# A decoder layer on one core: cross scores ahead of the self values, split keys and queries earlier on ScalarE, the self queries' low part later on VectorE

## The chip, the cores and the metric

One core of a Trainium2 chip runs the whole program. The metric is the time of one execution on the device in microseconds. A launch of this kernel takes 2206.82 us as the median of three runs (2197.82 to 2212.38).

## The reference

The input is x (4 sequences of 512 tokens by 256) and a context (4 by 512 by 192). Three sublayers follow each other, each added to its input and normalised over the 256 features.

- **Self attention** with 16 heads of 64. Of each row of 512 scores only those stay that reach the 51st largest (a tenth of 512); the softmax is over these, and the values pass a relu.
- **Cross attention** with 16 heads of 64 over the context, a plain softmax.
- **A mixture of 8 experts**, the best two for each token, each a gated silu of width 256.

```
dots = q @ k.T * 256 ** -0.5                 # self: scale of the full width
thresh = top_k(dots, 51)[-1];  p = softmax(where(dots >= thresh, dots, -max))
out = p @ relu(v)
sim = q2 @ k2.T * 64 ** -0.5;  out2 = softmax(sim) @ v2   # cross: q2 from x1, k2 and v2 from the context
```

## The kernel before, in words

Every engine runs its own program, written out by hand in its own order; semaphores tie the programs together. The work is cut into **groups**: one group is one half of a pair of heads over one sequence, four tiles of 128 by 512 scores (two query blocks for each of the two heads of a pair). There are 64 self groups and 64 cross groups. A loop over stages p from -1 to 104 (in the code `for p in range(-1, LAST + GROUPS)`, once in the program of each engine) works on self groups p, p-1, p-2, p-3 and p-4 in different steps of their lives, and on cross groups c = p - 25 and c - 1. So stages up to 24 hold self groups alone, stages 25 to 63 both, and stages from 67 to 88 cross groups alone; the experts follow. In the trace these stretches lie at about 57 to 504, 504 to 1615 and 1615 to 1985 us.

A self group is born as scores on TensorE (`self_scores`, two halves of two tiles), copied from PSUM by ScalarE (`copy_scores`, L846); VectorE finds the top 8 (`top`, L1041); GpSimd and ScalarE find a cut by counting in three rounds of four (`count`, L854 and L858); VectorE searches the 16 values below the cut (`next_below`, L1050 to L1061, two halves of two tiles) and picks the 51st (`pick`). GpSimd judges the pick (`judge`), TensorE sums the judgement over the rows (L679) in the bank in which self values are weighed, and VectorE reads it (`read_ok`). ScalarE takes the exponential (`exp_self`), VectorE masks it (`mask`, L1099), TensorE turns it (`turn_self`, L583), ScalarE copies the turned tile (`copy_turned_self`, L883), TensorE weighs the values (`weigh_values` into `os_ps`, L591).

A cross group is: scores (`cross_scores`, two halves), the row maxima on VectorE straight from PSUM (`maxima`, L1108), the exponential on ScalarE (`exp_cross`, L877), turning (`turn_cross`), copying (`copy_turned_cross`, L889), weighing (into `ox_ps`). Self and cross scores share the two score banks `sc`, so cross scores wait until ScalarE has copied the self scores of the same half, and self scores until the exponentials of the cross scores before them.

Each pair of heads needs projections. For a self pair they are in odd stages (`m` in the code): queries into `bank_a`, keys into `bank_b`, values into `bank_a` again (`project_v`). For a cross pair they are in even stages (`k`): values, keys, queries. To keep precision, queries and keys are split: ScalarE rounds the high part (`qs_high`, `ks_high`, `kx_high`, `qx_high`), VectorE computes the rest (`rest_of_q` L1113, `rest_of_k` L1118). The self values' projection waits until VectorE has read the queries' bank. Cross scores of a new pair wait for both rests. The context has 192 rows, so the second half of a cross projection contracts over 64 rows, the first over 128; for a self projection both contract over 128.

The inverse sums of a finished pair are spread over partitions by TensorE (`spread_inverse`, L601, in odd stages: self into `bank_b`, cross into `bank_a`) and copied by ScalarE (L925, L930). In half of the 16 stages of a sequence an output tile is made by eight matmuls on TensorE (L742), and VectorE adds and measures it (`add_rows`, L1133).

The order around the change, before: TensorE runs in a stage the sum of the judgement, the first half of the self scores, a turned cross half, the weighing of the self values, the two spreads (odd stages), the first half of the cross scores, the first half of turned self tiles, then projections, the weighing of the cross values, an output tile, and the second halves. ScalarE ends a stage with two third-round counts, the cross exponentials, two copies of turned tiles, two more counts, in even stages the high parts of the cross keys and queries, and the next self exponentials. VectorE, in odd stages, computes the low part of the self queries ahead of the second half of the search.

Of the kernel before, what the change touches and what calls it, by code (L numbers as in the profile page):

```python
# [15 lines left out]
P = 128  # L16
# [7 lines left out]
def decoder_kernel(nc, xT, x, ctxT, w_self, wo_self, bo_self, w_cross, wo_cross, bo_cross,  # L24
# [8 lines left out]
    NT = T // P  # L33
    TP = 2 * NT
# [14 lines left out]
    NG = B * GROUPS  # L49
# [16 lines left out]
    SCALE = {"self": float(D) ** -0.5, "cross": float(DH) ** -0.5}  # L66
# [5 lines left out]
    with ExitStack() as ctx:  # L72
# [175 lines left out]
        def after(eng, semaphore, value):  # L248

            if value > 0:  # L250
                eng.wait_ge(semaphore, value)

        def upto(value, most):

            return max(0, min(value, most))
# [47 lines left out]
        def outs_before(p):  # L303

            return sum(out_tile(q) is not None for q in range(p))
# [251 lines left out]
        def _(pe):  # L557
# [4 lines left out]

            def project_v(w, in0, in1, rows):

                for c in range(NT):
                    tok = slice(c * P, (c + 1) * P)
                    nc.tensor.matmul(bank_a[:, tok], in0[:, tok], w[:, 2, 0, :], start=True, stop=False)  # L567
                    last = nc.tensor.matmul(bank_a[:, tok], in1[:, tok], w[0:rows, 2, 1, :], start=False, stop=True)  # L568
                return last

            def scores(q_high, q_low, k_high, k_low, i, ready):
# [14 lines left out]
            def weigh_values(bank, v, tiles, half):  # L586


                for c in range(NT):
                    for h in range(2):  # L590
                        last = nc.tensor.matmul(bank[h * DH:(h + 1) * DH, half * 2 * P:(half + 1) * 2 * P],  # L591
                                                v[:, c, h * DH:(h + 1) * DH], tiles[:, h, c, :],
                                                start=(c == 0), stop=(c == NT - 1))
                return last
# [21 lines left out]
            def cross_scores(p, half):  # L616

                c = cross_group(p)
                if c is None:
                    return  # L620
                if half == 0 and c % 2 == 0:
                    pe.wait_ge(qkx_ready, c + 2)
                pe.wait_ge(ss_copied, upto(GT * p + 2 + 2 * half, GT * NG))
                after(pe, px_ready, 4 * c + 2 * half)
                scores(qx_high, qx_low, kx_high, kx_low, 2 * (c % 2) + half, sx_ready)
# [46 lines left out]
            for p in range(-1, LAST + GROUPS):  # L672
# [6 lines left out]
                    nc.tensor.matmul(ok_ps, ones_col[:], row_ok[:], start=True, stop=True).then_inc(ok_summed, 1)  # L679
                self_scores(p, 0)  # L680
                turn_cross(p, 2 * c - 1)
                if weigh is not None:
                    for h in range(2):
                        pe.wait_ge(turned_s[h], 2 * (weigh + 1))
                    pe.wait_ge(vs_copied, weigh // 2 + 1)
                    after(pe, ok_read, 2 * upto(p - 2, NG))
                    if weigh % 2 == 0:
                        after(pe, os_ready, weigh // 2)
                    weigh_values(os_ps, vs_sb[:, weigh // 2 % 3], ps_T, weigh % 2).then_inc(pvs_done, 1)
                n = spread_self(p)  # L690
                if n is not None:

# [6 lines left out]
                if n is not None:  # L699
# [2 lines left out]
                    after(pe, vs_copied, pairs_before(p))  # L702
                    pe.wait_ge(qkx_ready, 2 * crossed_before(p))
                    spread_inverse(bank_a, invx[:, n % 2]).then_inc(invx_spread, 1)
                cross_scores(p, 0)
                turn_self(p, 0)
                m, k = self_pair(p), cross_pair(p)
                if m is not None:
# [132 lines left out]
        def _(act):  # L841
# [60 lines left out]
            for p in range(-1, LAST + GROUPS):  # L902
                c = p - SHIFT
                new, cut, old, soon = self_group(p, 0), self_group(p, 1), self_group(p, 3), self_group(p, 2)
                m, k = self_pair(p), cross_pair(p)
                crossing, before = cross_group(p), cross_group(p, 1)
                if new is not None:
                    copy_scores(new, 0)
                    copy_scores(new, 1)
                if before is not None:  # L910
                    copy_turned_cross(2 * before + 1)
                n = self_pair(p - 1)
                if n is not None:

                    act.wait_ge(vs_proj, n + 1)
                    after(act, pvs_done, 2 * (n - 2))
                    nc.scalar.activation(vs_sb[:, n % 3].rearrange("p c d -> p (c d)"), bank_a[:], ACT.Relu).then_inc(vs_copied, 1)
                if cut is not None:
                    count(cut, 0, 0)
                    count(cut, 0, 1)  # L920
                n = spread_self(p)
                if n is not None:
                    act.wait_ge(invs_spread, n + 1)
                    after(act, os_ready, n)
                    nc.scalar.copy(invs_wide[:], bank_b[:]).then_inc(invs_copied, 1)  # L925
                n = spread_cross(p)
                if n is not None:
                    act.wait_ge(invx_spread, n + 1)
                    after(act, ox_ready, n)
                    nc.scalar.copy(invx_wide[:], bank_a[:]).then_inc(invx_copied, 1)  # L930
                if cut is not None:
                    count(cut, 0, 2)
                    count(cut, 0, 3)
                if crossing is not None:
                    exp_cross(2 * crossing, 0)
                    exp_cross(2 * crossing, 1)
                if old is not None:
                    exp_self(old, 2)
                    exp_self(old, 3)
                    copy_turned_self(old, 0)  # L940
                    copy_turned_self(old, 1)
                if k is not None:

                    act.wait_ge(vx_proj, k + 1)
                    after(act, pvx_done, 2 * (k - 1))
                    nc.scalar.copy(vx_sb[:, k % 2].rearrange("p c d -> p (c d)"), bank_a[:]).then_inc(vx_copied, 1)
                if new is not None:
                    copy_scores(new, 2)
                    copy_scores(new, 3)
                if m is not None:  # L950

                    act.wait_ge(qs_proj, m + 1)
                    after(act, ss_ready, TP * m)
                    nc.scalar.copy(qs_high[:], bank_a[:]).then_inc(qs_high_ready, 1)
                if cut is not None:
                    for i in range(GT):
                        count(cut, 1, i)
                if crossing is not None:
                    copy_turned_cross(2 * crossing)
                b = turning(p)  # L960
                if b is not None:

                    act.wait_ge(nt_ready, b + 1)
                    after(act, qx_proj, PAIRS * b)
                    for q in range(DC):
                        nc.scalar.copy(x1_T[:, q, :], pt[q][:]).then_inc(nt_copied, 1)
                if m is not None:

                    act.wait_ge(ks_proj, m + 1)
                    nc.scalar.mul(ks_high[:], bank_b[:], SCALE["self"]).then_inc(ks_high_ready, 1)  # L970
                if cut is not None:
                    count(cut, 2, 0)
                    count(cut, 2, 1)
                if crossing is not None:
                    exp_cross(2 * crossing + 1, 0)
                    exp_cross(2 * crossing + 1, 1)
                if old is not None:
                    copy_turned_self(old, 2)
                    copy_turned_self(old, 3)
                if cut is not None:  # L980
                    count(cut, 2, 2)
                    count(cut, 2, 3)
                if k is not None:

                    act.wait_ge(kx_proj, k + 1)
                    after(act, sx_ready, TP * k)
                    nc.scalar.mul(kx_high[:], bank_b[:], SCALE["cross"]).then_inc(kx_high_ready, 1)
                    act.wait_ge(qx_proj, k + 1)
                    nc.scalar.copy(qx_high[:], bank_a[:]).then_inc(qx_high_ready, 1)
                if soon is not None:  # L990
                    exp_self(soon, 0)
                    exp_self(soon, 1)
                b = p - SORT
                if 0 <= b < B - 1:
                    copy_x2(b)
                if p == SORT + B - 1:
                    route_exp(0, 0, EARLY)
# [26 lines left out]
        def _(dve):  # L1024
# [278 lines left out]
            for p in range(-1, LAST + GROUPS):  # L1303
# [35 lines left out]
                tile = out_tile(p)  # L1339
                if tile is not None:  # L1340
                    add_rows(tile, outs_before(p))
                if m is not None:
                    rest_of_q(bank_a, qs_low, qs_high, qks_ready, qs_high_ready, m + 1)
                if low is not None:
                    next_below(low, 2)
                    pick(low)
                if tile is not None and tile[2] == NT - 1:
                    normalise_rows(tile, outs_before(p))
# [133 lines left out]
```

## Time and profile before

| | |
|---|---|
| median of three runs | 2206.82 us (2197.82 to 2212.38) |
| the profiled execution | 2213.82 us, span 2212.1 us from the first to the last instruction |
| busy share of the span | TensorE 74%, VectorE 67%, ScalarE 66%, GpSimd 15% |
| mean granted clock of TensorE | 0.863 of 2.4 GHz |
| self groups alone, 57 to 504 us | 446.7 us |
| both kinds of groups, 504 to 1615 us | 1111.1 us |
| cross groups alone, 1615 to 1985 us | 370.2 us |
| experts, from 1985 us | 227 us |

The busy shares are means over stretches that are limited by different things, so they say little about one change; the table of the stretches is the first thing to look at. TensorE's busy time is modelled from pipelined records. A granted clock of 1.0 is 2.4 GHz, and 0.5 is 1.2 GHz. An idle time in a row stands in square brackets with what ended it.

### The profile page before, as it was taken

To read this page: it belongs to the slowest core of one execution; us is meant where nothing else is said; L and a number is where in the kernel's file an instruction comes from. 1 tells how busy PE (TensorE), PEld (TensorE's weight loads), DVE (VectorE), ACT (ScalarE), POOL (GpSimd) and SP (SyncE) were. 2 spreads that over 40 slices of the span, in tenths; PEclk is the share of its full clock that TensorE was granted. 3 is DMA by queue.
4 is the path that set the end of the run, shared out by engine and by line. 5 is a ranking of instruction groups with operands and counts; after the bars stand their busy time and mean duration, and the time that the engine had idled before them with its cause. 6 is when DMAs were issued, how large, how long until landed. Compare 5 with 4: busy or idle time off the path is not lost.

```text
span 2212.1 us, 35274 instructions
## 1 busy us (share of the span) xinstructions
PE 1640.0 (74%) x9612; PEld 1090.3 (49%) x9612; DVE 1491.1 (67%) x3681; ACT 1468.7 (66%) x3672; POOL 327.8 (15%) x1060
## 2 busy tenths in 40 slices
PE   3655656667888888788787887887688888683992
PEld 2433334444555555555455554554455556453881
DVE  3878988887878878677788777777743232523335
ACT  5888887778888878777788777778543434330220
POOL 1121211111111111111111111112100000211006
PEclk8777777789899999899899998998789898886996
DMA  3000000000000000000000000000000152101234
GB/s 98 13 11 9 25 9 13 11 20 20 16 25 18 16 16 25 23 16 16 32 18 19 16 26 22 16 11 18 8 11 20 46 196 78 48 23 38 86 96 133
DMA packets 60558, 75.26 MB, mean 34 GB/s; under 512 B 5760, under 2 KB 53376, under 8 KB 60032
## 3 DMA queue, kind: packets, MB, share of 16 engines
q1 hardware_dynamic: 57216, 63.99, 9.4%
q0 software_dynamic: 3072, 8.39, 1.2%
q8 instruction: 81, 1.33, 0.2%
q14 instruction: 189, 1.55, 0.2%
HBM read 51.39 MB, written 20.97 MB: 33 GB/s over the span
## 4 chain that ended last, share of the span: by engine, by line
PE 39%; issue 26%; DVE 23%; ACT 6%; POOL 3%; DVEq 2%; DMA 1%; POOLq 0%; SPq 0%; ACTq 0%
PE sc L577 7%; PE os_ps L591 5%; PE pt L583 5%; PE bank_b L742 4%; DVE next L1061 4%; PE ox_ps L591 3%; DVE below L1050 3%; DVE neg_max L1108 3%; DVE ps_sb L1099 2%; PE sc L826 2%; PE bank_a L568 2%; PE bank_a L567 2%; POOL y_pick L540 1%; DVE below L1058 1%; PE bank_a L601 1%
## 5 line engine op out<-in xcount | busy, mean ns | idle before, releaser
L854 ACT ACTIVATE side_unused<-s_sb,neg_cut 128x512 bf16<-128x512 f32 x512 | 366.2, 736 | 0.0
L1108 DVE TENSOR_REDUCE neg_max<-sc 128x1 f32<-128x512 f32 x256 | 164.4, 684 | 219.0 <-PE sc L577 218.9
L877 ACT ACTIVATE px_sb<-sc,neg_max 128x512 f32<-128x512 f32 x256 | 174.6, 692 | 206.6 <-DVE neg_max L1108 206.6
L1099 DVE SCALAR_TENSOR_TENSOR ps_sb<-s_sb,found,ps_sb 128x512 f32<-128x512 f32 x256 | 181.6, 746 | 121.6 <-issue 89.7
L846 ACT ACTIVATE s_sb<-sc 128x512 f32<-128x512 f32 x256 | 151.2, 602 | 140.3 <-PE sc L577 140.2
L583 PE MATMUL pt<-ident,ps_sb 128*128 128x128 f32 x1024 | 152.2, 292 | 99.7 <-ACT px_T L889 51.2
L591 PE MATMUL os_ps<-ps_T,vs_sb 128*64 128x256 f32 x1024 | 183.7, 521 | 37.5 <-DVE rows_ok L1080 37.5
L858 ACT ACTIVATE side<-s_sb,neg_cut 128x512 bf16<-128x512 f32 x256 | 183.8, 726 | 22.4 <-POOL neg_cut L446 22.4
L583 PEld LDWEIGHTS pt<-ident,ps_sb 128*128 128x128 f32 x1024 | 117.2, 148 | 158.7 <-issue 92.2
L583 PE MATMUL pt<-ident,px_sb 128*128 128x128 f32 x1024 | 167.2, 312 | 36.2 <-ACT px_sb L877 34.8
L889 ACT COPY px_T<-pt 128x512 f32<-128x512 f32 x256 | 139.6, 601 | 73.3 <-PE pt L583 71.9
L442 POOL TENSOR_SCALAR p_tmp<-sides 128x4 f32<-128x4 f32 x128 | 37.0, 289 | 932.8 <-ACT side_unused L854 932.8
L583 PEld LDWEIGHTS pt<-ident,px_sb 128*128 128x128 f32 x1024 | 130.3, 159 | 89.8 <-ACT px_sb L877 51.0
L867 ACT ACTIVATE ps_sb<-s_sb,neg_top 128x512 f32<-128x512 f32 x256 | 172.2, 733 | 0.0
L1058 DVE MATCH_REPLACE8 below<-next,below 128x512 f32<-128x512 f32 x256 | 171.0, 675 | 0.0
L1041 DVE MAX8 top<-s_sb 128x8 f32<-128x512 f32 x256 | 164.2, 681 | 9.6 <-ACT s_sb L846 7.0
L679 PE MATMUL os_ps<-row_ok,ones_col 128*1 128x4 f32 x128 | 12.3, 167 | 210.6 <-POOL row_ok L476 210.0
L1050 DVE SCALAR_TENSOR_TENSOR below<-side,s_sb 128x512 f32<-128x512 bf16 x256 | 165.1, 682 | 0.0
L1055 DVE MAX8 next<-below 128x8 f32<-128x512 f32 x256 | 164.1, 682 | 0.0
L1061 DVE MAX8 next<-below 128x8 f32<-128x512 f32 x256 | 163.4, 679 | 0.0
L591 PEld LDWEIGHTS os_ps<-ps_T,vs_sb 128*64 128x64 f32 x1024 | 96.9, 190 | 115.6 <-issue 105.1
L883 ACT COPY ps_T<-pt 128x512 f32<-128x512 f32 x256 | 137.5, 597 | 3.5 <-PE pt L583 3.5
(227 smaller groups left out, 3467.4 us busy)
## 6 DMA issues: line engine op xcount, KB each, us to landing
ws_pair<-w_self SPq DMA_DIRECT2D x96, 128.0 KB, 2.0
wx_pair<-w_cross SPq DMA_DIRECT2D x96, 128.0 KB, 2.0
x_pages<-blank SPq DMA_DIRECT2D x2, 2944.0 KB, 15.6
x_page<-x_pages SPq DMA_DIRECT2D x23, 256.0 KB, 2.8
y_rows<-y_page SPq DMA_DIRECT2D x23, 256.0 KB, 2.1
w_gu<-w_gate_up SPq DMA_DIRECT2D x8, 512.0 KB, 5.0
x_T<-xT SPq DMA_DIRECT2D x4, 512.0 KB, 4.1
x_res<-x SPq DMA_DIRECT2D x4, 512.0 KB, 4.1
```

The source lines that it names most:

```text
L583: last = nc.tensor.transpose(bank[:, c * P:(c + 1) * P], probs_tile[:, c * P:(c + 1) * P], ident[:])
L591: last = nc.tensor.matmul(bank[h * DH:(h + 1) * DH, half * 2 * P:(half + 1) * 2 * P], v[:, c, h * DH:(h + 1) * DH], tiles[:, h, c, :], sta ...
L854: ins = nc.scalar.activation(side_unused[:, i, :], s_sb[:, j, i, :], ACT.Sign, bias=neg_cut[:, j, c, i:i + 1], scale=1.0, accum_out=sides[ ...
L858: ins = nc.scalar.activation(side[:, j % 2, i, :], s_sb[:, j, i, :], ACT.Sign, bias=neg_cut[:, j, c, i:i + 1], scale=1.0, accum_out=sides[ ...
L867: nc.scalar.activation(ps_sb[:, i, :], s_sb[:, g % RING, i, :], ACT.Exp, bias=neg_top[:, g % RING, i:i + 1], scale=1.0).then_inc(exp_ready, 1)
L877: nc.scalar.activation(px_sb[:, k, :], sc[h][:], ACT.Exp, bias=neg_max[:, k:k + 1], scale=1.0, accum_out=sumx[:, pair % 2, at:at + 1]).the ...
L1041: nc.vector.max(top8[:, g % RING, i, :], s_sb[:, g % RING, i, :]).then_inc(top_ready, 1)
L1050: nc.vector.scalar_tensor_tensor(out=below[:, i % 2, :], in0=side[:, j % 2, i, :], scalar=-CUT, in1=s_sb[:, j, i, :], op0=ALU.mult, op1=AL ...
L1058: nc.vector.match_replace(below[:, i % 2, :], next16[:, i, 0:8], below[:, i % 2, :], TAKEN).then_inc(below_step, 1)
L1061: nc.vector.max(next16[:, i, 8:16], below[:, i % 2, :]).then_inc(below_step, 1)
L1099: nc.vector.scalar_tensor_tensor(out=ps_sb[:, i, :], in0=s_sb[:, g % RING, i, :], scalar=found[:, g % RING, 1, i:i + 1], in1=ps_sb[:, i, : ...
L1108: nc.vector.tensor_reduce(neg_max[:, k:k + 1], sc[h][:], AX.X, ALU.max, negate=True).then_inc(max_ready, 1)
```

## The change

Four moves, none of which adds or removes an instruction.

1. TensorE: `cross_scores(p, 0)` and the two spreads now stand ahead of the weighing of the self values, the scores first.
2. TensorE: `project_v` runs its four matmuls over the first part of the contraction, then the four over the second, where it alternated. The flag that opens the bank stands on the first matmul, the one that closes it on the last.
3. ScalarE, even stages: `kx_high` stands ahead of the second cross exponentials, `qx_high` right behind the copies of the turned tiles; the last two counts come behind both.
4. VectorE, odd stages: the second half of the search (`next_below(low, 2)`) comes ahead of `rest_of_q`.

The hunks stand in the order of the list: TensorE, ScalarE, VectorE; conditions on one line with their bodies are shortened.

```diff
 def project_v(w, in0, in1, rows):
-    for c in range(NT):
-        tok = slice(c * P, (c + 1) * P)
-        nc.tensor.matmul(bank_a[:, tok], in0[:, tok], w[:, 2, 0, :], start=True, stop=False)
-        last = nc.tensor.matmul(bank_a[:, tok], in1[:, tok], w[0:rows, 2, 1, :], start=False, stop=True)
+    for part, source in enumerate((in0, in1)):
+        for c in range(NT):
+            tok = slice(c * P, (c + 1) * P)
+            last = nc.tensor.matmul(bank_a[:, tok], source[:, tok], w[0:(P, rows)[part], 2, part, :], start=(part == 0 and c == 0), stop=(part == 1 and c == NT - 1))
...
     self_scores(p, 0)
     turn_cross(p, 2 * c - 1)
+    cross_scores(p, 0)
+    n = spread_self(p)
...
+    n = spread_cross(p)
...
     if weigh is not None:
...
-    n = spread_self(p)
...
-    n = spread_cross(p)
...
-    cross_scores(p, 0)
     turn_self(p, 0)
...
     if cut is not None: count(cut, 2, 0); count(cut, 2, 1)
+    if k is not None:
+        act.wait_ge(kx_proj, k + 1)
+        after(act, sx_ready, TP * k)
+        nc.scalar.mul(kx_high[:], bank_b[:], SCALE["cross"]).then_inc(kx_high_ready, 1)
     if crossing is not None: exp_cross(2 * crossing + 1, 0); exp_cross(2 * crossing + 1, 1)
     if old is not None: copy_turned_self(old, 2); copy_turned_self(old, 3)
+    if k is not None:
+        act.wait_ge(qx_proj, k + 1)
+        nc.scalar.copy(qx_high[:], bank_a[:]).then_inc(qx_high_ready, 1)
     if cut is not None: count(cut, 2, 2); count(cut, 2, 3)
-    if k is not None:
...
-        nc.scalar.mul(kx_high[:], bank_b[:], SCALE["cross"]).then_inc(kx_high_ready, 1)
...
-        nc.scalar.copy(qx_high[:], bank_a[:]).then_inc(qx_high_ready, 1)
...
+    if low is not None: next_below(low, 2)
     if m is not None: rest_of_q(bank_a, qs_low, qs_high, qks_ready, qs_high_ready, m + 1)
-    if low is not None: next_below(low, 2); pick(low)
+    if low is not None: pick(low)
```

## Rows read from the trace of the kernel before

**Rows 1.** Page, chain that ended last: shares of the span by engine.
```profile
PE 39%; issue 26%; DVE 23%; ACT 6%; POOL 3%; DVEq 2%; DMA 1%; POOLq 0%; SPq 0%; ACTq 0%
```

**Rows 2.** Windows of three stretches: length, busy us (instructions) per engine, clock, DMA.
```profile
57.00:503.70 446.70, 276.59 (x1516) 171.90 (x1516) 381.19 (x985) 361.06 (x925) 82.33 (x338) 0.77 0.05 14
503.70:1614.80 1111.10, 879.65 (x5508) 574.31 (x5507) 876.61 (x2127) 885.68 (x2250) 160.45 (x609) 0.91 0.06 19
1614.80:1985.00 370.20, 313.12 (x1790) 203.31 (x1791) 118.23 (x275) 152.06 (x346) 33.60 (x33) 0.87 0.19 63
```

**Rows 3.** Waits, 503 to 1614 us: engine, line <- releaser: total us, times, longest.
```profile
DVE neg_max L1108 <- PE sc L577: 58.6, 36, 6.9
DVE kx_low L1118 <- ACT kx_high L987: 57.7, 21, 4.8
```

**Rows 4.** Timeline of PE (start us, us, instruction): two values projections, ends.
```profile
1114.85 0.39 PE L567 MATMUL bank_a<-ws_pair,x_T 128*128 128x128 f32 x2
...
1116.41 0.39 PE L568 MATMUL bank_a<-ws_pair,x_T 128*128 128x128 f32 x2
...
1127.51 0.39 PE L567 MATMUL bank_a<-wx_pair,ctx_T 128*128 128x128 f32 x2
...
1130.32 0.49 PE L568 MATMUL bank_a<-wx_pair,ctx_T 64*128 64x128 f32 x2
```

**Rows 5.** Timeline of ACT, two consecutive stages without output tiles.
```profile
1108.72 0.60 ACT L846 ACTIVATE s_sb<-sc 128x512 f32<-128x512 f32 x1 [0.89 <-PE sc L577]
...
1141.04 0.69 ACT L877 ACTIVATE px_sb<-sc,neg_max 128x512 f32<-128x512 f32 x1 [0.88 <-DVE neg_max L1108]
...
1142.38 1.07 ACT L883 COPY ps_T<-pt 128x512 f32<-128x512 f32 x2
...
1144.74 0.61 ACT L987 ACTIVATE kx_high<-bank_b 128x512 fp32r<-128x512 f32 x1
...
1146.92 0.62 ACT L846 ACTIVATE s_sb<-sc 128x512 f32<-128x512 f32 x1
```

**Rows 6.** Timeline of PE, the same stages.
```profile
1097.02 3.50 PE L591 MATMUL os_ps<-ps_T,vs_sb 128*64 128x256 f32 x16 [1.44 <-DVE rows_ok L1080]
1100.34 1.06 PE L601 MATMUL bank_b<-ident,invs 128*64 128x128 f32 x16
...
1102.20 0.50 PE L577 MATMUL sc<-kx_high,qx_low 64*128 64x512 f32 x2
...
1143.52 1.09 PE L583 MATMUL pt<-ident,px_sb 128*128 128x128 f32 x8
```

**Rows 7.** Timeline of DVE, the same stages.
```profile
1103.18 1.29 DVE L1108 TENSOR_REDUCE neg_max<-sc 128x1 f32<-128x512 f32 x2 [2.29 <-PE sc L577]
...
1145.38 0.69 DVE L1118 SCALAR_TENSOR_TENSOR kx_low<-bank_b,kx_high 128x512 fp32r<-128x512 f32 x1 [2.59 <-ACT kx_high L987]
```

**Rows 8.** Windows: the two stages as one stretch, columns as in rows 2.
```profile
1096.80:1146.80 50.00, 40.27 (x260) 25.72 (x260) 40.99 (x102) 44.11 (x113) 6.90 (x30) 0.93 0.06 17
```

**Rows 9.** Timeline, a stage with an output tile.
```profile
990.89 3.72 PE L742 MATMUL bank_b<-wo_x,ox_T 128*128 128x256 f32 x16
...
994.65 0.42 DVE L1133 TENSOR_TENSOR y_sb<-bank_b,x_res 128x256 f32<-128x256 f32 x1
...
997.32 0.69 DVE L1113 TENSOR_TENSOR qs_low<-bank_a,qs_high 128x512 fp32r<-128x512 f32 x1 [1.50 <-ACT qs_high L954]
```

**Rows 10.** Timeline, a stage with self groups alone.
```profile
384.47 0.69 DVE L1113 TENSOR_TENSOR qs_low<-bank_a,qs_high 128x512 fp32r<-128x512 f32 x1
...
392.49 0.19 PE L679 MATMUL os_ps<-row_ok,ones_col 128*1 128x4 f32 x2 [5.23 <-POOL row_ok L476]
```

**Rows 11.** Waits, 1614 to 1985 us.
```profile
DVE neg_max L1108 <- PE sc L577: 160.3, 43, 15.2
```

**Rows 12.** Timeline, two stages with cross groups alone.
```profile
1764.75 0.68 DVE L1113 TENSOR_TENSOR qx_low<-bank_a,qx_high 128x512 fp32r<-128x512 f32 x1
...
1766.61 0.50 PE L577 MATMUL sc<-kx_high,qx_low 64*128 64x512 f32 x2
```

More of the change, by code:

```diff
@@ L681, in _ @@
                 turn_cross(p, 2 * c - 1)
[L682 to L689, printed above, removed]
+                cross_scores(p, 0)
                 n = spread_self(p)
@@ L704, in _ @@
                     spread_inverse(bank_a, invx[:, n % 2]).then_inc(invx_spread, 1)
-                cross_scores(p, 0)
+                if weigh is not None:
+                    for h in range(2):
+                        pe.wait_ge(turned_s[h], 2 * (weigh + 1))
+                    pe.wait_ge(vs_copied, weigh // 2 + 1)
+                    after(pe, ok_read, 2 * upto(p - 2, NG))
+                    if weigh % 2 == 0:
+                        after(pe, os_ready, weigh // 2)
+                    weigh_values(os_ps, vs_sb[:, weigh // 2 % 3], ps_T, weigh % 2).then_inc(pvs_done, 1)
                 turn_self(p, 0)
@@ L982, in _ @@
                     count(cut, 2, 3)
-                if k is not None:
-                    act.wait_ge(kx_proj, k + 1)
-                    after(act, sx_ready, TP * k)
-                    nc.scalar.mul(kx_high[:], bank_b[:], SCALE["cross"]).then_inc(kx_high_ready, 1)
-                    act.wait_ge(qx_proj, k + 1)
-                    nc.scalar.copy(qx_high[:], bank_a[:]).then_inc(qx_high_ready, 1)
                 if soon is not None:
@@ L1341, in _ @@
                     add_rows(tile, outs_before(p))
+                if low is not None:
+                    next_below(low, 2)
                 if m is not None:
@@ L1344, in _ @@
                 if low is not None:
-                    next_below(low, 2)
                     pick(low)
```

## The prediction

> **What bounds the kernel now.** The page's chain of waits comes first: no engine holds it, TensorE has 39%, VectorE 23%, and 26% is issue time [rows 1]. So I cut the span at the three kinds of stages [rows 2]. With self groups alone VectorE is busy 381 of 447 us and sets the pace. With cross groups alone it is TensorE, 313 of 370 us, and VectorE waits 160 us there for its scores [rows 11]. Between them, for 1111 us, TensorE, VectorE and ScalarE are each busy 877 to 886 us: every engine waits a fifth of the time, each for another. There the list of waits tells what VectorE waits for: 58.6 us for cross scores, 57.7 us for the high part of the cross keys, 21 times, so 2.75 us each [rows 3]. The change aims at both.
>
> I took two consecutive stages without an output tile as the sample: 50.0 us long, with ScalarE busy for 44.1, VectorE 41.0, TensorE 40.3 [rows 8]. No reordering can bring this pair under 44.1 us.
>
> **The values projection.** A cross projection lasts from 1127.51 to 1130.32 + 0.49 = 1130.81: 3.30 us. The self projection, with the same matmuls but 128 rows in both parts, takes 1114.85 to 1116.80: 1.95 us [rows 4]. Even the cross projection's 128-row matmuls stand twice as far apart, so it is the alternation between 64 and 128 rows that costs, not the 64 rows. After the change there is one such turn in place of seven, and I take 1.95 us: a gain of 1.35 us, between 0 (if something else slows it) and 1.35, since 64 rows have no reason to beat 128. The self projection gains nothing. The Trainium skill says in TensorEngine Tiling, Key Properties, that a change of tiling mode drains TensorE; the rows agree, and by that rule too the cross projection falls to the self one's time.
> Where TensorE sets the pace, with cross groups alone, 11 of the 32 cross projections remain: 11 x 1.35 = 15 us.
>
> **ScalarE's order, even stages.** The keys' high part runs at 1144.74, behind two exponentials, two copies and two counts; ScalarE had idled 0.88 us ahead of the exponentials [rows 5]. The 0.61 us of work now fits into that gap. VectorE's 2.59 us of waiting [rows 7] ends. The queries' high part follows the copies at 1142.38 + 1.07 = 1143.45 instead of 1145.35: VectorE is done with both low parts 1.9 us earlier. ScalarE itself gains only about 0.45 us: counts, exponentials and the copies of the next self scores (1146.92) are the same work behind.
>
> **Cross scores in front, odd stages.** Now VectorE computes both low parts until about 1146.7 and reads the flag, and weighing starts near 1147.0; scores come 1102.20 - 1097.02 = 5.2 us behind its start [rows 6]. After, they wait for ScalarE's two copies, which end near 1148.1 (1146.92 and twice 0.6), less 0.45: they start 4.5 us earlier. VectorE's 2.29 us [rows 7] are gone, and with the 1.9 us above it is some 4 us earlier.
> The price is on TensorE. It finishes turning at 1143.52 + 1.09 = 1144.6 and then has nothing until 1147.65: 3 us idle, where the weighing began after a wait of 1.44 [rows 6]. Everything behind it in the queue (turned self tiles, query projection, cross values, second self scores) starts about 0.6 us later than now in an odd stage. In an even stage, where the weighing filled that gap without a wait, it is 3 us later, less 1.35 of the projection. ScalarE already waits 0.89 us for those second self scores [rows 5], so it is what is late next. The two spreads move with the scores and are also needed earlier by ScalarE: nothing added.
> After an idle stretch TensorE has run at half clock: the weighing took 3.50 us there, and the spread behind it, at full clock again, about 0.9 [rows 6]. So two bounds for the pair, followed through both stages with these durations. At full clock ScalarE bounds it, 44.1 + 1.6 us of waits left = 45.7, a gain of 4.3. With half clock after every idle stretch ScalarE waits 4.4 us for TensorE: 48.5, a gain of 1.5. The pair's granted clock was 0.93 [rows 8]; as the idle stretches grow I take 2.6, below the middle.
>
> **VectorE's order, odd stages.** With cross groups present, the self queries' high part would come too late for a VectorE that is 4 us earlier (it waited 1.50 us for it already in a stage with an output tile [rows 9]); behind the search it costs nothing, and the self values' projection, which waits for it, falls into the time in which TensorE waits for the judgement. With self groups alone it is a loss: the low part runs at 384.47 with no wait, and would move behind 5 us of search, to end near 390.1. The projection starts there, after TensorE has idled, at half clock: 3.9 us, to 394.0, while the sum of the judgement runs at 392.49 now, after an idle time of 5.23 [rows 10]. It is queued behind the projection; VectorE waits up to 1.2 us for it. 11 such stages: 13 us at most, nothing at least; I take 8, near the bad end because the clock is 0.77 there [rows 2]. SP's loads of the next weights wait for the projections too, a stage ahead of their use; GpSimd's queue is not passed.
>
> **Stages with an output tile.** The tile takes 3.72 us on TensorE, and VectorE adds it without a wait [rows 9]. A VectorE that is early, with TensorE's tail late, just waits here. Followed through such a pair: -1 to +1.2 us. I take 0.3.
>
> **Cross groups alone.** The low part of the queries ends at 1764.75 + 0.68 = 1765.43, and the scores start at 1766.61, as a spread stands between [rows 12]. After, they follow directly, and 0.7 us sooner because the keys' part is out of the way; the spread then fills time. TensorE's work behind gains 0.7 us, less than the scores, because its own time binds.
>
> **The sum.** Both kinds: of 20 pairs 10 are plain (2.6 each), 2 also turn x1 (1 each), 8 have output tiles (0.3 each): 30 us. Cross alone: 11 x (1.35 + 0.7) = 22 us. Self alone: 8 us lost. Together 44 us off 2213.8 us, which was the profiled execution (span 2212.1): 2169.8. That execution was 7.0 us above the median of 2206.8, so I predict **2163 us**.
>
> **Rivals.** A change of 1% (22 us) is about what a measurement can tell from none.
> - *TensorE stays at full clock* (17%): 10 x 4.3 + 2 x 2 + 8 x 1.2 = 57, cross 22, nothing lost: 79 us, **2128**. For it: the pair's clock of 0.93. Against: longer idle stretches.
> - *Hidden anyway* (17%): ScalarE, at 44.1 of 50 us, and the output tiles take back what VectorE gains; what stays is 15 us of projections less 8: **2200**. For it: ScalarE's copies barely move (0.45 us).
> - *Slower, by TensorE's empty wait* (10%): cross scores now hold TensorE's queue for ScalarE's copies, and the weighing that filled the time runs behind, at half clock, each stage. A pair then loses twice 1.75 us (3.50 against half of it), 0.6 and 3 - 1.35, and gains 2.75 from the keys: 3 us x 20 = 60, and 8, less 22: **2253**. It decides where ScalarE waits for second self scores by over 2.75 us more a pair. For it: 3.50 at 1097.02 [rows 6]; against: the clock average of 0.91 over the stretch [rows 2] in spite of waits. The Trainium skill (TensorE: Matmul & The Clock Gate, Why this matters for your kernels) warns of this, that idle gaps between bursts bring the clock back to its lower level. The rows show such a slow burst, so by that rule this rival holds.
> - *The alternation isn't what slows the cross projection* (6%): 15 us with cross groups alone and some 8 (20 pairs x 0.4) before go: **2186**. Against it: the spacing of the 128-row matmuls [rows 4].
>
> **Chances and range.** My forecast has the remaining 50%, with an own range of 2135 to 2192. Faster by over 1% (under 2184.7): 43 of my 50, 17, 3 of the 6: 63%. Within 1%: 7, 16 of 17, 3, 2 of the 10: 28%. Slower: 8 and 1: 9%. The range 2115 to 2208 takes in the full clock's case and the hidden one, and leaves out the slower one and a tenth at its edges.
>
> **What would show it.** Right: a cross projection near 2 us; the wait of the cross keys' low part near zero; first maxima in stages with both kinds without a wait, and TensorE idle some 3 us ahead of cross scores; a wait of VectorE for output tiles that grows; VectorE reading the judgement late with self groups alone. The stretch of both kinds near 1080 us, cross alone near 348, self alone near 455. Wrong: second self scores that keep ScalarE waiting over 2 us in most plain stages (the slower case), a clock under 0.88 there, or ScalarE above 95% busy in plain pairs (the full gain).

## The result and the profile after

The changed kernel takes 2170.53 us (median of four runs, 2166.13 to 2173.14), the kernel before 2207.37 beside it: a ratio of 0.9836, with a 95% interval of 0.9804 to 0.9868. That is 37 us between the medians; the profiled executions, one of each kernel, show 2212.1 - 2170.6 = 41.5 us between their spans. 2163 us was predicted, in a range of 2115 to 2208. The total is near the forecast, but two of its three terms are not, so the stretches come first. The windows of the changed kernel, cut at the same work as in [rows 2] (length, busy us and instructions per engine, granted clock, DMA; the last row is the experts):

```profile
57.00:509.50 452.50, 280.04 (x1520) 187.01 (x1518) 381.27 (x984) 360.26 (x924) 79.61 (x334) 0.74 0.05 14
509.50:1608.50 1099.00, 865.05 (x5498) 571.08 (x5498) 867.53 (x2124) 884.30 (x2250) 139.48 (x606) 0.90 0.07 19
1608.50:1943.00 334.50, 281.84 (x1796) 191.38 (x1797) 119.08 (x277) 152.96 (x347) 34.20 (x37) 0.92 0.21 70
1943.00:2170.00 227.00, 147.37 (x711) 127.88 (x710) 94.06 (x252) 39.96 (x72) 44.99 (x45) 0.83 0.28 86
```

| stretch | before | after | moved | predicted |
|---|---|---|---|---|
| self groups alone | 446.7 | 452.5 | +5.8 | +8 |
| both kinds | 1111.1 | 1099.0 | -12.1 | -30 |
| cross groups alone | 370.2 | 334.5 | -35.7 | -22 |

With cross groups alone the clock rose from 0.87 to 0.92 and TensorE was busy for 31 us less. With both kinds, where the change was to earn most, little came. The list of waits of that stretch, 512 to 1615 us (engine, line <- releaser: total us, times, longest):

```profile
ACT s_sb L846 <- PE sc L577: 119.1, 38, 5.7
DVE ps_sb L1101 <- ACT ps_sb L867: 70.2, 43, 3.7
DVE y_sb L1135 <- PE bank_b L742: 59.1, 16, 4.6
PE sc L577 <- issue: 54.3, 19, 3.2
PE sc L577 <- ACT s_sb L846: 46.6, 21, 3.5
DVE neg_max L1110 <- PE sc L577: 29.8, 23, 9.0
DVE qx_low L1115 <- ACT qx_high L988: 25.6, 20, 2.3
```

Over the same work before, 508 to 1621 us, ScalarE's wait for second self scores and VectorE's for the output tiles were:

```profile
ACT s_sb L846 <- PE sc L577: 87.9, 36, 5.7
...
DVE y_sb L1133 <- PE bank_b L742: 15.5, 9, 1.9
```

VectorE's two targets went as planned: the wait for cross scores fell from 58.6 to 29.8, and of the wait for the cross keys' high part, 57.7 us [rows 3] and 52.9 over the same work, 2.3 are left, with 25.6 for that of the queries in its place. But TensorE now stands idle ahead of the cross scores for 54.3 + 46.6 = 101 us, 40 times. Both entries are one wait: each time the scores start within 0.15 us of the end of ScalarE's second copy, also where the profile names no releaser (issue). One plain pair of stages (without an output tile), TensorE (start us, us, instruction, idle time before it and its releaser):

```profile
1143.11 1.09 PE L583 MATMUL pt<-ident,px_sb 128*128 128x128 f32 x8
1147.42 0.50 PE L577 MATMUL sc<-kx_high,qx_low 64*128 64x512 f32 x2 [3.21 <-issue]
...
1172.79 0.79 PE L577 MATMUL sc<-kx_high,qx_low 64*128 64x512 f32 x2 [2.67 <-ACT s_sb L846]
...
1174.36 2.86 PE L591 MATMUL os_ps<-ps_T,vs_sb 128*64 128x256 f32 x16
1177.14 1.09 PE L583 MATMUL pt<-ident,ps_sb 128*128 128x128 f32 x8
1178.07 2.14 PE L568 MATMUL bank_a<-wx_pair,ctx_T 128*128 128x128 f32 x16
```

and the end of ScalarE's copies of the first self scores in the first stage, its copies of the second ones in both, VectorE's low parts and first maxima, and the mask behind:

```profile
1147.09 0.23 ACT L846 ACTIVATION_READ_ACCUMULATOR s_sb<-sc 128x1 f32 x1
...
1159.23 0.60 ACT L846 ACTIVATE s_sb<-sc 128x512 f32<-128x512 f32 x1 [2.25 <-PE sc L577]
...
1183.02 0.60 ACT L846 ACTIVATE s_sb<-sc 128x512 f32<-128x512 f32 x1 [2.02 <-PE sc L577]
...
1140.79 0.69 DVE L1120 SCALAR_TENSOR_TENSOR kx_low<-bank_b,kx_high 128x512 fp32r<-128x512 f32 x1 [0.86 <-ACT kx_high L978]
...
1143.57 0.69 DVE L1115 TENSOR_TENSOR qx_low<-bank_a,qx_high 128x512 fp32r<-128x512 f32 x1 [2.09 <-ACT qx_high L988]
...
1148.38 1.29 DVE L1110 TENSOR_REDUCE neg_max<-sc 128x1 f32<-128x512 f32 x2
...
1171.00 0.75 DVE L1101 SCALAR_TENSOR_TENSOR ps_sb<-s_sb,found,ps_sb 128x512 f32<-128x512 f32 x1 [3.31 <-ACT ps_sb L867]
```

In the first of these stages the first maxima come without a wait, as foretold; in the second they wait 0.82 us. But TensorE waits 3.21 and 2.67 us, the first time until ScalarE's copy ends at 1147.09 + 0.23 = 1147.32. It runs scores and weighing behind the second wait at the lower clock (0.79 us in place of 0.50; the weighing in 2.86, where the cross values' weighing with as many matmuls takes 1.95; the granted clock from 1172.7 to 1177.2 us is 0.62), and its second self scores keep ScalarE waiting for 2.25 and 2.02 us. What VectorE won at the first maxima it loses in part at the mask, here 3.31 us behind a late ScalarE: the mask's waits over the stretch (for ScalarE and issue together) grew from 75.0 to 92.9 us.

### The profile page after: what moved, and what is told of

Its sections match the earlier page's. It is cut to its first block, busy times and chain, and to the rows that moved or that the text cites. A ratio compares the mean times of both kernels' runs of the same rounds, so it can differ in the third digit from the quotient of the medians.

```text
span 2170.6 us, 35274 instructions
## 1 busy us (share of the span) xinstructions
PE 1598.1 (74%) x9612; PEld 1090.1 (50%) x9612; DVE 1483.2 (68%) x3681; ACT 1467.6 (68%) x3672; POOL 305.4 (14%) x1060
## 4 chain that ended last, share of the span: by engine, by line
PE 43%; issue 23%; ACT 15%; DVE 13%; POOL 4%; DVEq 1%; DMA 1%; POOLq 0%; ACTq 0%; SPq 0%
PE sc L577 8%; PE pt L583 5%; ACT side_unused L854 5%; PE ox_ps L591 4%; PE bank_b L742 4%; PE os_ps L591 4%; PE bank_a L568 4%; ACT s_sb L846 2%; ACT side L858 2%; DVE ps_sb L1101 2%; PE bank_b L601 2%; DVE next L1063 2%; PE sc L826 2%; PE bank_a L601 2%; DVE below L1052 2%
## 5 line engine op out<-in xcount | busy, mean ns | idle before, releaser
L583 PE MATMUL pt<-ident,ps_sb 128*128 128x128 f32 x1024 | 156.8, 298 | 116.1 <-DVE ps_sb L1101 65.3
L858 ACT ACTIVATE side<-s_sb,neg_cut 128x512 bf16<-128x512 f32 x256 | 184.2, 730 | 21.7 <-POOL neg_cut L446 21.6
L583 PE MATMUL pt<-ident,px_sb 128*128 128x128 f32 x1024 | 153.8, 295 | 36.2 <-ACT px_sb L877 36.0
L577 PE MATMUL sc<-kx_high,qx_low 64*128 64x512 f32 x256 | 99.2, 606 | 106.3 <-issue 54.3
L442 POOL TENSOR_SCALAR p_tmp<-sides 128x4 f32<-128x4 f32 x128 | 28.0, 219 | 1030.3 <-ACT side_unused L854 1030.3
L583 PEld LDWEIGHTS pt<-ident,px_sb 128*128 128x128 f32 x1024 | 120.3, 150 | 88.1 <-ACT px_sb L877 51.3
L591 PE MATMUL os_ps<-ps_T,vs_sb 128*64 128x256 f32 x1024 | 150.2, 445 | 0.0
L591 PE MATMUL ox_ps<-px_T,vx_sb 128*64 128x256 f32 x1024 | 127.5, 392 | 0.0
```

Of the source, the lines that this page charges most:

```text
L577: ins = nc.tensor.matmul(sc[h][:], queries[rows, cols], keys[rows, :], start=(m == 0), stop=(m == 2))
L583: last = nc.tensor.transpose(bank[:, c * P:(c + 1) * P], probs_tile[:, c * P:(c + 1) * P], ident[:])
L858: ins = nc.scalar.activation(side[:, j % 2, i, :], s_sb[:, j, i, :], ACT.Sign, bias=neg_cut[:, j, c, i:i + 1], scale=1.0, accum_out=sides[ ...
```

## The experiments

In the table, parts 1 to 4 are the four moves of the change. Each experiment was timed in four or five executions beside the kernel before, so the ratios compare and not the medians. For the stretches in this table all profiles are cut at the same work: at the top 8 of self group 25, and at the first row maxima of cross groups 41 and 63 (the first has the start of the program in it, the last the experts). A stretch comes from one profile of each kernel. Executions of one kernel lie 3 to 15 us apart, and the profiled one of the kernel before, at 2213.8 us, is 6 us above its median; so gains by stretches come out some us larger than by the ratios, and a few us in them tell nothing.

| kernel | ratio (95%) | self | both | cross | rest |
|---|---|---|---|---|---|
| before | 1 | 508.0 | 1113.4 | 347.2 | 243.5 |
| after | 0.9836 (0.9804 to 0.9868) | 512.5 | 1102.6 | 311.1 | 244.4 |
| V: part 2 alone | 0.9837 (0.9823 to 0.9851) | 506.3 | 1103.1 | 315.5 | 244.9 |
| S: part 3 alone | 0.9771 (0.9757 to 0.9784) | 506.2 | 1077.6 | 325.3 | 242.5 |
| C: part 1 alone | 1.0240 (1.0225 to 1.0255) | 502.7 | 1174.4 | 341.1 | 246.1 |
| L: part 4 alone | 0.9944 (0.9929 to 0.9960) | 513.6 | 1087.8 | 347.4 | 243.1 |
| N: after, without part 1 | 0.9524 (0.9511 to 0.9538) | 512.9 | 1033.7 | 312.7 | 244.3 |
| W: after, weighing first | 0.9452 (0.9439 to 0.9465) | 514.9 | 1022.7 | 312.4 | 243.8 |
| F: after, gap filled | 0.9692 (0.9679 to 0.9705) | 510.1 | 1074.0 | 312.1 | 242.5 |
| B: W, part 4 beside cross groups only | 0.9422 (0.9409 to 0.9435) | 507.5 | 1024.3 | 308.0 | 244.2 |
| P: before, context padded | 0.9852 (0.9824 to 0.9880) | 505.3 | 1103.4 | 315.0 | 246.1 |
| Q: W, without part 4 | 0.9617 (0.9591 to 0.9642) | 507.6 | 1057.7 | 307.6 | 243.4 |

**V: the values projection alone**, in the order of all first parts and then all second ones.

```diff
-                for c in range(NT):
...
+                for part, source in enumerate((in0, in1)):
+                    for c in range(NT):
```

> Only the new order of the values projection. Theory (a change between 64-row and 128-row matmuls costs TensorE time, so the old order turns seven times): each cross projection falls from 3.3 to about 2 us, the stretch with cross groups alone shortens by about 15 us (11 x 1.35), the stretch with both by up to 10; near 2188 us in all. Rival (the time is due to something else, such as two parts of one accumulation following each other): the projection stays at 3.3 us and the time at 2207.

0.9837, nearly all with cross groups alone: 31.7 us there, where 15 were priced. The projection of those stages in the kernel before, first and last pair of its matmuls, and in the changed kernel (timelines of TensorE):

```profile
1647.45 0.79 PE L567 MATMUL bank_a<-wx_pair,ctx_T 128*128 128x128 f32 x2
...
1652.52 0.79 PE L568 MATMUL bank_a<-wx_pair,ctx_T 64*128 64x128 f32 x2
```
```profile
1642.25 2.24 PE L568 MATMUL bank_a<-wx_pair,ctx_T 128*128 128x128 f32 x16
```

The old one takes 1652.52 + 0.79 - 1647.45 = 5.86 us, as it runs at the lower clock; 3.30 us, which the prediction priced, is its time at the higher one [rows 4]. Five of the eleven projections in this stretch were of that kind before. The eleven together took 50.0 us before and take 26.7 in V, so 23 of the 31.7 us are their own time; 11 x (3.30 - 2.14) = 13 of these would come at the higher clock alone, 2.14 being what a projection takes in V there. The rest lies elsewhere in the stretch, whose granted clock rises from 0.87 to 0.93.

**S: ScalarE's order alone.**

```diff
+                if k is not None:
+                    ...
+                    nc.scalar.mul(kx_high[:], bank_b[:], SCALE["cross"]).then_inc(kx_high_ready, 1)
                 if crossing is not None:
                     exp_cross(2 * crossing + 1, 0)
...
```

> Only ScalarE's order in even stages. Theory (VectorE's wait for the high part of the cross keys lies on the path): the stretch with both kinds gains 1 to 2 us for each of 20 pairs, the stretch with cross groups alone 0.7 us for each of 11: 2207 to about 2175. Rival (hidden: ScalarE and TensorE bound the pairs, the wait moves to the queries' part or to the judgement's): within 8 us of 2207.

0.9771: by itself this is more than the whole change. 35.8 us come with both kinds, as expected, and 21.9 with cross groups alone, where 0.7 x 11 = 8 were. What it does on TensorE is seen in two lists of its waits, before (508 to 1621 us) and S (506 to 1584 us):

```profile
PE os_ps L679 <- POOL row_ok L476: 74.5, 34, 6.6
...
PE os_ps L591 <- DVE rows_ok L1080: 36.9, 18, 2.4
```
```profile
PE os_ps L679 <- POOL row_ok L476: 67.8, 34, 6.6
...
PE os_ps L591 <- DVE rows_ok L1082: 4.0, 11, 0.4
```

The weighing waited 36.9 us for the flag that VectorE reads behind both low parts. With the high parts early, 4.0 are left: the weighing no longer waits, and so nothing is left for part 1 to hide in front of it.

**C: the cross scores and spreads in front, alone.**

```diff
+                cross_scores(p, 0)
+                n = spread_self(p)
...
                 if weigh is not None:
...
```

> Only TensorE's cross scores and spreads in front of the weighing. Theory (TensorE's queue now stands empty for 3 us a stage, runs at half clock behind it, and ScalarE gets the second self scores later): the stretch with both kinds loses, 0 to 40 us, the stretch with cross groups alone gains about 10: 2200 to 2235 us. Rival (VectorE's earlier maxima pay): both stretches gain, under 2190 us.

Slower: 1.0240, with 61.0 us lost with both kinds, where 40 were expected at most. Its waits there (503 to 1677 us), and its window:

```profile
ACT s_sb L846 <- PE sc L577: 135.5, 39, 6.0
...
DVE y_sb L1133 <- PE bank_b L742: 79.2, 16, 5.5
...
PE sc L577 <- issue: 60.0, 19, 3.7
...
PE sc L577 <- ACT s_sb L846: 35.7, 20, 2.7
```
```profile
502.70:1677.10 1174.40, 912.30 (x5512) 593.73 (x5510) 869.73 (x2126) 887.20 (x2248) 141.88 (x609) 0.88 0.06 18
```

TensorE's queue is held for 96 us by scores that wait for ScalarE's copies, and ScalarE and the output tiles wait for what stands behind them: 135.5 and 79.2 us, from 87.9 and 15.5 before. TensorE was busy for 912 us with the work that took it 881 before (508 to 1621 us), and the granted clock fell from 0.90 to 0.88: about half of the loss shows as slower matmuls.

**L: the low part of the self queries behind the search, alone.**

```diff
+                if low is not None:
+                    next_below(low, 2)
                 if m is not None:
                     rest_of_q(bank_a, qs_low, qs_high, qks_ready, qs_high_ready, m + 1)
                 if low is not None:
-                    next_below(low, 2)
                     pick(low)
```

> Only VectorE's low part of the self queries behind the search. Theory (with self groups alone the values projection waits for it and holds the judgement's sum back): that stretch loses 5 to 9 us, the stretch with both kinds is within 5 us of before: 2210 to 2218 us. Rival (the wait falls into idle time everywhere): 2207, the stretch with self groups alone unchanged.

A miss: a loss was expected, and it is faster, 0.9944. It does lose 5.6 us with self groups alone, but gains 25.6 with both kinds. (In all that is 20 us by the profiles and 12 by the ratio, so a part of the 25.6 is the chance of one profile.) TensorE's waits there (513 to 1601 us), against those of the kernel before above:

```profile
PE os_ps L591 <- DVE rows_ok L1080: 40.0, 19, 2.4
PE os_ps L679 <- POOL row_ok L476: 30.7, 20, 6.6
...
PE bank_a L567 <- DVE qs_low L1113: 22.0, 11, 2.9
```

The sum of the judgement is the first thing in TensorE's stage, and it waits for GpSimd, which waits for the pick at the search's end. With the search first, that wait falls from 74.5 to 30.7 us; the projection that now waits for the low part costs 22.0 of it. Difference 21.8, against 25.6 measured.

Together the four parts alone make -10.3 - 35.8 + 61.0 - 25.6 = -10.7 us with both kinds, and the whole change made -10.8: there they add up, to within what one profile can tell. With cross groups alone they don't (-31.7 - 21.9 - 6.1 + 0.2 = -59.5, against -36.1): V and S each bring that stretch to a clock of 0.92 to 0.93, and the whole change has no more than 0.93. That the clock's gain can be won only once is the likely reason; no run separates it.

**N: the changed kernel without part 1** (weighing, spreads, cross scores, as before).

```diff
-                cross_scores(p, 0)
...
+                cross_scores(p, 0)
                 turn_self(p, 0)
```

> The whole change without its first part: the weighing of the self values and the spreads stand ahead of the cross scores again. Theory (the front scores alone cost 61 us in the stretch with both kinds, because TensorE's queue then stands and waits for ScalarE's copies, and that price is paid in the whole change too): that stretch falls from 1103 to about 1041 us, the whole to 2092 to 2115 us. Rival (the front scores are what lets the other parts pay, so the gains don't add): 2150 to 2180 us.

0.9524. With both kinds it is 1102.6 - 1033.7 = 69 us shorter than the whole change, so there the scores in front cost about what they cost alone.

**W: weighing, cross scores, spreads.** The scores stay ahead of the spreads; the weighing goes back to the front.

```diff
+                if weigh is not None:
+                    ...
+                    weigh_values(os_ps, vs_sb[:, weigh // 2 % 3], ps_T, weigh % 2).then_inc(pvs_done, 1)
                 cross_scores(p, 0)
                 n = spread_self(p)
...
```

> The whole change, but TensorE weighs the self values first, then runs the cross scores, then the spreads. Theory (the weighing fits into the wait for ScalarE's copies and the scores lose nothing by it): under 2115 us, the stretch with both kinds near 1040 us. Rival (any order other than the old one delays ScalarE's copies of the inverses as much): 2140 us or more.

0.9452, and 80 us less than the changed kernel with both kinds, from where the weighing stands alone. From N it differs only in that the scores stand ahead of the spreads: that order is worth 11.0 us there, so what cost was not to run the scores earlier, but to run them ahead of the weighing. TensorE in a stage of W, and its waits for the scores over the stretch (515 to 1537 us):

```profile
1123.01 1.09 PE L583 MATMUL pt<-ident,px_sb 128*128 128x128 f32 x8
1124.03 1.95 PE L591 MATMUL os_ps<-ps_T,vs_sb 128*64 128x256 f32 x16
1126.55 0.50 PE L577 MATMUL sc<-kx_high,qx_low 64*128 64x512 f32 x2 [0.57 <-ACT s_sb L846]
```
```profile
ACT s_sb L846 <- PE sc L577: 47.9, 16, 3.7
...
DVE y_sb L1135 <- PE bank_b L742: 21.7, 16, 2.1
...
PE sc L577 <- issue: 12.3, 14, 0.9
```
```profile
514.90:1537.60 1022.70, 837.94 (x5515) 550.43 (x5516) 869.71 (x2128) 884.55 (x2252) 142.98 (x609) 0.94 0.07 20
```

Where the changed kernel idles for 3 us, W weighs for 1.95 and waits for 0.57. ScalarE's wait for second self scores falls from 119.1 to 47.9 us, that of the output tiles from 59.1 to 21.7, and the clock rises from 0.90 to 0.94.

**F: the gap filled.** The changed kernel, with four matmuls that nobody reads issued ahead of the cross scores, into free partitions of the bank of self values.

```diff
                 turn_cross(p, 2 * c - 1)
+                if weigh is not None and cross_group(p) is not None:
+                    ...
+                    for _ in range(4):
+                        nc.tensor.matmul(os_ps[DH:P, (weigh % 2) * 2 * P + 8:(weigh % 2 + 1) * 2 * P], ident[:, DH:P], wo_s[:, 0, 8:2 * P], start=True, stop=True)
                 cross_scores(p, 0)
```

> The whole change, and four matmuls whose results nobody reads run in the gap ahead of the cross scores, in stages with both kinds. Two theories of what the front scores cost. Half clock: with the gap filled TensorE stays at 2.4 GHz, the spreads and the weighing behind it take 1.0 and 1.95 us, and 20 to 40 us come back: 2130 to 2150 us. Position alone: the queue behind the scores starts as late as before, so the time stays within 10 us of 2170, or rises by what the added matmuls hold up.

0.9692, faster with more work, by 28.6 us with both kinds. There (510 to 1584 us):

```profile
510.10:1584.10 1074.00, 901.56 (x5844) 585.58 (x5844) 874.69 (x2127) 885.14 (x2252) 144.45 (x609) 0.95 0.07 19
```

The granted clock rises from 0.90 to 0.95. The order is the same, so 29 of the 69 us that N wins are the clock's. The other 40 no run takes apart; what is left of the cause in F is that the weighing still stands behind the scores, and ScalarE's wait for second self scores is still near that of the changed kernel (105 us against 119). The Trainium skill (TensorE: Matmul & The Clock Gate, Why this matters for your kernels) warns that idle gaps between bursts of matmuls bring the clock back to its lower level; F agrees: with the gaps filled the granted clock is 0.95 in place of 0.90.

**P: the alternation.** The kernel before, with the context's second part filled up with zero rows to 128 and the old interleaved order kept.

```diff
-                    project_v(wx_pair, ctx_T0, ctx_T1, CTX1).then_inc(vx_proj, 1)
+                    project_v(wx_pair, ctx_T0, ctx_T1, P).then_inc(vx_proj, 1)
```

> The kernel before with one thing changed: the second part of the context is filled up with zero rows to 128, and the cross values projection contracts 128 rows in both of its parts, in the old interleaved order (first part, second part, tile by tile). If it is the alternation of 128 and 64 rows that makes this projection slow, it now takes about 2.0 us instead of 3.30, and the time is that of the kernel with the values projection reordered alone: ratio 0.983 to 0.988, nearly all of it behind the both-kinds stretch. If it is the order in which the parts add up (two matmuls in a row into the same columns of the bank), the projection stays at 3.3 us and the time at 0.997 to 1.003.

0.9852, the time of V. Its cross projection (first and last pair of matmuls):

```profile
1120.98 0.39 PE L569 MATMUL bank_a<-wx_pair,ctx_T 128*128 128x128 f32 x2
...
1122.54 0.39 PE L570 MATMUL bank_a<-wx_pair,ctx_T 128*128 128x128 f32 x2
```

1122.54 + 0.39 - 1120.98 = 1.95 us, with the parts still alternating: the change between 128 and 64 rows was the price, not the order in which the parts add up. The Trainium skill (TensorEngine Tiling, Key Properties) says that a change of tiling mode drains TensorE; P and V agree, at 1.95 us and 2.14 in place of 3.30.

**Q: W without part 4**, and **B: W with part 4 only in stages that hold cross groups.**

```diff
+                late = crossing is not None
-                if low is not None:
+                if low is not None and late:
                     next_below(low, 2)
                 if m is not None:
                     rest_of_q(bank_a, qs_low, qs_high, qks_ready, qs_high_ready, m + 1)
                 if low is not None:
+                    if not late:
+                        next_below(low, 2)
                     pick(low)
```

> The kernel with weighing ahead of the cross scores and the spreads, with part 4 undone everywhere (the low part of the self queries before the search, as in the kernel before). Alone, part 4 was worth about 25 us in the both-kinds stretch, against 6 lost in the self-alone one. If it is still worth that here, this runs at 2100 to 2112 (ratio 0.952 to 0.958) and its both-kinds stretch is 20 to 26 us longer than that of the kernel with the search moved only beside cross groups. If the weighing in front has already taken away what part 4 saved (the cross scores come later in TensorE's queue, so VectorE has the time), it runs at 2078 to 2088 (0.942 to 0.946).

> As the order with the weighing first, and the low part of the self queries behind the search only in stages that hold cross groups. Theory (the move costs with self groups alone and pays with both kinds): the first stretch returns from 512 to about 506 us, so 5 to 7 us under the kernel with the weighing first. Rival (the loss in the first stretch comes from another part): no difference between the two.

Q at 0.9617 is slower than expected: part 4 is worth 33.4 us with both kinds here, more than alone. The sum of the judgement waits, in Q (508 to 1565 us) and in B (507 to 1532 us):

```profile
PE os_ps L679 <- POOL row_ok L476: 63.6, 32, 6.6
```
```profile
PE os_ps L679 <- POOL row_ok L476: 27.3, 26, 6.6
```

63.6 - 27.3 = 36.3 us, close to the 33.4. B, at 2082.93 us, gets the part where it earns and leaves it out where it costs: 6.5 us less than W, and 6% less than the kernel before. It is the best version found.

## Why the prediction was right and wrong

**Right in its sum, wrong in its largest step.** The whole was forecast at -44 against the profiled execution's own time and measured at -41.5 between the profiles, -37 between the medians. Three steps make that, and errors of opposite signs met: with both kinds 18 us less came than forecast, with cross groups alone 14 more. That the sum came out is luck.

**The cross scores in front**: this is the step that failed. The prediction had TensorE's empty wait of 3 us, the half clock behind it and ScalarE's late second scores all written down, and took 2.6 us of gain per plain pair nonetheless. Part 1 costs 61 us with both kinds alone (C) and 69 in the whole (N). Both of the forecast's bounds for a pair were gains, as VectorE's earlier first maxima were taken to outweigh TensorE's lateness; the three plain pairs in the middle, among whose stages the sample lay, gained 0.3 us each, below both bounds, and 4.5 each without part 1 (N). The sign by which it was to be called wrong (ScalarE waiting over 2 us for second self scores in most plain stages) is nearly there: in 8 of the 18 plain stages the wait is over 2 us and in 7 more 1.7 to 2.0, where none was over 1.1 before; in C it is over 2 us in 12.

So the mechanism of the slower rival was right, and its price was not. Its 60 us stand near C's 61 by chance: they are what remains after gains of 2.75 us a pair from the keys and 1.35 from the projection, which C does not have. Without these the rival charges 7.1 us a pair, 142 for 20 pairs, over twice what C measured; to the other parts it gave 82, where V, S and L bring 72.

**ScalarE's order** was not given a sum of its own; it was worked into the pair's 4 us of VectorE, together with part 1. Alone it brought 35.8 us with both kinds (S), because the flag that holds the weighing is read behind both low parts: 36.9 us of TensorE's waiting became 4.0. The prediction had that wait as 1.44 us in one row [rows 6], and did not count it over the stages.

**VectorE's order beside cross groups** was priced at nothing. It is worth 25.6 us (L), 33.4 with the weighing first (Q against B): the search, which comes earlier, ends in the pick that GpSimd's judgement and the front of TensorE's queue wait for. The prediction asked what the moved instruction would delay, not what the one passing it would bring forward. With self groups alone the mechanism was right and the size near: 8 us were forecast, 5.8 measured. The five kernels with the part there take 512.8 us to the cut on the mean, the seven without it 506.2, so 6.6 us. Waits with self groups alone, in the changed kernel (57 to 509 us):

```profile
PE os_ps L679 <- POOL row_ok L476: 64.9, 10, 7.9
PE pt L583 <- DVE ps_sb L1101: 53.5, 17, 5.2
PE bank_a L568 <- DVE qs_low L1115: 47.9, 11, 4.9
DVE rows_ok L1081 <- PE os_ps L679: 16.0, 19, 1.3
```

The projection waits for the low part 11 times, 4.4 us each, as followed through there (4.9 at most, where the prediction took the search to last 5). And VectorE reads the judgement late, as foretold: in ten stages by 1.1 to 1.3 us, where up to 1.2 were priced, and its wait there grew from 4.1 to 16.0 us. TensorE waits less for the judgement itself, 64.9 us from 135.5 before, as the projection's wait now stands ahead of it in the queue.

**The cross projection** was right in its mechanism (P) and its duration: 2.14 us, where 1.95 was taken. The one turn that is left accounts for it: (3.30 - 1.95) / 7 turns = 0.19 us each, and 1.95 + 0.19 = 2.14. The term with cross groups alone was mis-sized: 11 x (1.35 + 0.7) = 22, measured 35.7. The 3.30 us came from a row at the higher clock in another stretch, while five of the eleven projections in this one ran at the lower; the stretch's 0.87 stood in [rows 2]. Of V's 31.7 us 13 are the turns at the higher clock, near the 15 priced, 10 more the projections' at the lower one, and 8 lie in other work of the stretch; what of these 8 is the clock's no run takes apart.

**Stages with an output tile** were given a gain of 0.3 us a pair. The ten pairs with a tile or with the turning of x1 lost 0.8 us on the mean, measured from first maxima to first maxima, and the plain ones gained 2.0 (the first five, ahead of any cross tile), 0.3 (the three in the middle) and 4.0 (the last two), where 2.6 was taken. In the terms of the forecast's sum the plain pairs brought 19 us of 26, and the other ten lost 8 where 4 were to be gained. The growing wait for the tiles came as foretold: 15.5 us before, 59.1 after; with the weighing first it is 21.7.

## What to carry to other kernels

On an engine that works its queue in order, as TensorE did here, an instruction that may have to wait belongs behind work that is ready: ask of every move what stands ready behind the new front, and count the idle time that it makes in every stage. When two instructions swap, follow both: the one that now comes earlier may release the front of another engine's queue. And take a duration from the stretch in which it is to be saved, at the clock granted there.

## What the runs showed of the hardware

A turn between matmuls over 128 and over 64 rows costs 0.19 us at the higher clock, and filling up to 128 rows with zeros removes it without a reorder (3.30 to 1.95 us). Four matmuls whose result nobody reads, issued into each idle gap ahead of the cross scores, made the kernel 29 us faster, by raising the granted clock of a stretch from 0.90 to 0.95.
